# First experts' rows ahead of their weights, two weight loads moved up, and the last pair combined before the last division

## The diff under test

- The loads of `W0` and `cs` are issued behind the second of the eight pieces of `x`, no more behind the eighth.
- In an expert stage a fifth unit's rows are loaded before the loop, and in the loop each unit's rows come one step earlier, ahead of that step's expert weights in the queue.
- In the last two rounds of layer 1's attention VectorE works in another order: the sum that keeps batch 30 comes right behind its division, and the last pair is combined and gated before the last division. A new function adds the first half's product and the offset's part to the rows ahead of the division; behind the output product there are left one multiplication and one addition over half of the pair.
- GpSimd waits for its moments between scatters only in rounds that have scatters.

```diff
--- before.py
+++ after.py
@@ -454,11 +454,12 @@
         load(i)
     if n == 0:
         first_stage_loads(e, m, s)
+    load(4)
     for i in range(x.n):
+        if i + 5 < x.n:
+            load(i + 5)
         if n == 0 and 1 <= i < x.n - 4:
             expert_weights(e, m, s, i + 4)
-        if i + 4 < x.n:
-            load(i + 4)
     for k in range(4):
         e.wait_ge(Y[k], 32 * len(range(k, x.n, 4)))
 
@@ -537,8 +538,9 @@
     e.dma_start(m.VG[:, 0:P], a["w0"][:, 8 * P:9 * P]).then_inc(s.wv0, 16)
     for k in range(8):
         e.dma_start(m.XN[:, 8 * k:8 * k + 8, :], m.xv[:, 8 * k:8 * k + 8, :]).then_inc(s.x[k], 16)
-    e.dma_start(m.W0, a["w0"][:, 0:8 * P].rearrange("c (m n) -> c m n", m=8)).then_inc(s.w0, 16)
-    e.dma_start(m.cs[:], a["c_cs"]).then_inc(s.w0, 16)
+        if k == 1:
+            e.dma_start(m.W0, a["w0"][:, 0:8 * P].rearrange("c (m n) -> c m n", m=8)).then_inc(s.w0, 16)
+            e.dma_start(m.cs[:], a["c_cs"]).then_inc(s.w0, 16)
     e.wait_ge(s.zero_ready, 1)
     for k in range(8):
         e.wait_ge(s.x[k], 16)
@@ -727,7 +729,8 @@
         for n in range(10):
             if n == 5 and t + 3 < NB:
                 windows(e, m, s, t + 3)
-            slot_moment(e, s, t, n)
+            if rows:
+                slot_moment(e, s, t, n)
             if n in at:
                 i, k = rows[at.index(n)]
                 e.wait_ge(s.slots, 2)
@@ -740,6 +743,7 @@
             expert_results(e, m, s, m.x1, 1)
         for p in pairs_combined(t - 1)[1] + pairs_combined(t)[0]:
             sum_last(e, m, s, p)
+    assert pairs_combined(NB) == ([NP - 1], []) and not pairs_combined(NB - 1)[1]
 
 
 def route_consts(e, m, s, r):
@@ -1366,12 +1370,38 @@
     U = m.ZU[z]
     e.wait_ge(s.fex, p + 1)
     e.wait_ge(s.given, 2 * p + 2)
-    if p == NP - 1:
-        e.wait_ge(s.fx, p)
     e.tensor_tensor(U, U, m.SS[:, at:at + 4, :], ALU.mult).then_inc(s.taken, 1)
     e.wait_ge(s.taken, p + 1)
     e.wait_ge(s.zx[z], 16 * (p // NF + 1))
     e.tensor_tensor(m.ZX[z], U, m.ZX[z], ALU.add).then_inc(s.fx, 1)
+
+
+def offset_last(e, m, s, o):
+
+
+    p = NP - 1
+    z, at = p % NF, 4 * (p % (KEPT // 2))
+    U, X, W = m.ZU[z], m.ZX[z], m.ZE[z]
+    e.wait_ge(s.fex, p + 1)
+    e.wait_ge(s.given, 2 * p + 1)
+    o.mark(e.tensor_tensor(W[:, 0:2, :], U[:, 0:2, :], m.SS[:, at:at + 2, :], ALU.mult))
+    o.mark(e.tensor_tensor(W[:, 2:4, :], U[:, 2:4, :], bcast(m.OB, 1, 2), ALU.mult))
+    o.wait()
+    e.wait_ge(s.zx[z], 16 * (p // NF + 1))
+    e.tensor_tensor(X, W, X, ALU.add).then_inc(s.given, 1)
+
+
+def end_last(e, m, s, o):
+
+    p = NP - 1
+    z = p % NF
+    U, X, W = m.ZU[z], m.ZX[z], m.ZE[z]
+    e.wait_ge(s.o1, NB)
+    e.wait_ge(s.given, 2 * p + 2)
+    o.mark(e.tensor_tensor(W[:, 2:4, :], m.PS[6][:, 0:256].rearrange("p (c n) -> p c n", c=2), U[:, 2:4, :], ALU.mult))
+    o.wait()
+    e.wait_ge(s.fx, p)
+    e.tensor_tensor(X[:, 2:4, :], W[:, 2:4, :], X[:, 2:4, :], ALU.add).then_inc(s.fx, 1)
 
 
 def expert_dve(e, m, s, x, n, bias):
@@ -1488,13 +1518,22 @@
             end_dve(e, m, s, o, NG - 1, 1)
         if t == 6:
             next(gate)
+        if t == NB:
+            combine_last(e, m, s, o, NP - 1)
+            gate_last(e, m, s, NP - 1)
+            offset_last(e, m, s, o)
+            divide_second(e, m, s, t - 1)
+            end_last(e, m, s, o)
+            break
         if t >= 1 and t - 1 != MOE_AFTER:
             divide_second(e, m, s, t - 1)
+        if t == NB - 1:
+            keep_second(e, m, s, t - 1)
         for p in pairs_combined(t - 1)[1]:
             gate_last(e, m, s, p)
         for p in pairs_combined(t)[0]:
             combine_last(e, m, s, o, p)
-        if t >= 1 and t - 1 != MOE_AFTER:
+        if t >= 1 and t - 1 != MOE_AFTER and t < NB - 1:
             keep_second(e, m, s, t - 1)
         if t + 1 < NB:
             maxima_dve(e, m, s, t + 1, 1)
@@ -1511,8 +1550,6 @@
             combine_last(e, m, s, o, p)
         for p in pairs_combined(t)[0]:
             gate_last(e, m, s, p)
-            if p == NP - 1:
-                sum_last(e, m, s, p)
         if t == MOE_AFTER:
             expert_dve(e, m, s, m.x1, 1, lambda i: m.b2s[:, i // 8, :])
 
```

## The computation

```python
xn = layernorm(x)
s = attn0(xn)           # 16 heads of 8; causal product of two rotated score matrices, no softmax; s = y @ Wout.T
g = silu(ffn0(xn))      # 8 experts, the best 2 per token, gelu, and a shared expert; divided by the row's largest value
x = x + s * g
xn = layernorm(x)
# attn1: 16 heads, sparse pattern
attn = softmax(where(allowed, q @ k.T * sigmoid(u) / sqrt(8), -inf))
s = (attn @ v) @ o_w + o_b
# ffn1: 8 experts with a capacity of 2048 rows, the best 2 per token, relu
y = einsum('tk,tkd->td', gates * valid, gathered)
x = x + s * silu(y)
```

## Where the time went without the edit

| what | value |
|---|---|
| time, median of 3 | 1744.53 us |
| profiled execution, its own time | 1756.03 us |
| its span | 1754.8 us |
| PE busy | 1647.1 us (94%) |
| DVE busy | 982.6 us (56%) |
| ACT busy | 988.9 us (56%) |
| POOL busy | 827.7 us (47%) |
| chain that ended last, PE's share | 76% |
| mean granted TensorE clock | 0.987 |

### One profiled run, no edit

How to read it: one execution, slowest core, us unless ns; L and a number is a source line. 1 busy time by engine, 2 the same in 40 slices (tenths; PEclk the granted TensorE clock), 3 DMA queues, 4 the chain that set the end, 5 groups by cost and what they waited for, 6 DMA issues and landing times.

```text
span 1754.8 us, 49765 instructions
## 1 busy us (share of the span) xinstructions
PE 1647.1 (94%) x19349; PEld 1185.7 (68%) x19353; DVE 982.6 (56%) x2079; ACT 988.9 (56%) x2043; POOL 827.7 (47%) x906
## 2 busy tenths in 40 slices
PE   7899999999999999999999899888888999999996
PEld 5544455555547998988787566555556999996664
DVE  6688898777772222222999676444443222226785
ACT  5666666766664444444555466555455444445773
POOL 7233588777773544543122102555553555552322
PEclk9999999999999999999999999999999999999999
DMA  9900003000015777774342100111112323223433
GB/s 337 395 2 2 14 28 96 29 24 29 29 38 161 228 222 223 222 225 128 106 135 77 52 3 14 38 37 36 36 35 57 85 83 98 85 64 89 118 103 92
DMA packets 172423, 170.05 MB, mean 97 GB/s; under 512 B 20800, under 2 KB 139584, under 8 KB 169248
## 3 DMA queue, kind: packets, MB, share of 16 engines
q1 hardware_dynamic: 151440, 128.76, 24.4%
q0 software_dynamic: 16832, 34.64, 5.7%
q10 hardware_dynamic: 3920, 3.46, 0.7%
HBM read 97.16 MB, written 69.63 MB: 95 GB/s over the span
## 4 chain that ended last, share of the span: by engine, by line
PE 76%; issue 6%; DVE 5%; POOL 3%; ACT 3%; another core or an unknown queue 3%; DMA 2%; SPq 2%; ACTq 0%; DVEq 0%; POOLq 0%
PE ps L1797 12%; PE ps L1788 12%; PE ps L1591 10%; PE ps L1615 4%; PE ps L1747 4%; PE ps L1555 4%; PE ps L1719 3%; PE ps L1682 3%; PE ps L1836 3%; PE ps L1824 3%; PE ps L1751 3%; PE ps L1556 2%; PE ps L1728 2%; ACT s_PX L852 2%
## 5 line engine op out<-in xcount | busy, mean ns | idle before, releaser
L595 POOL DMA_INDIRECT xd<-s_XN,s_slots x256 | 250.9, 980 | 138.3 <-issue 73.8
L786 ACT ACTIVATE s_S<-ps 128x512 f32<-128x512 f32 x384 | 210.0, 595 | 153.0 <-PE ps L1591 142.7
L1452 DVE TENSOR_TENSOR s_PP<-ps,s_S 128x1024 f32<-128x1024 f32 x192 | 234.6, 1222 | 91.6 <-PE ps L1591 57.4
L852 ACT ACTIVATE s_PX<-ps,s_scl 128x1024 f32<-128x1024 f32 x128 | 135.6, 1110 | 204.1 <-PE ps L1728 204.1
L1591 PE MATMUL ps<-s_QM,s_KK 32*128 32x512 f32 x1536 | 244.4, 644 | 5.1 <-ACT s_S L786 4.8
L1302 DVE TENSOR_REDUCE s_RS<-ps 128x8 f32<-128x1024 f32 x128 | 150.8, 1219 | 158.2 <-remote 84.3
L612 POOL DMA_INDIRECT yd<-s_Y,s_to x142 | 135.9, 957 | 147.9 <-DVE s_to L1389 108.6
L867 ACT ACTIVATE s_HH<-ps,s_LG 128x256 f32<-128x256 f32 x284 | 123.8, 473 | 145.1 <-PE ps L1788 144.9
L628 POOL TENSOR_SCALAR_AFFINE_SELECT s_S<-s_S 128x1024 f32<-128x1024 f32 x128 | 140.5, 1098 | 125.9 <-ACT s_S L786 118.2
L612 POOL DMA_INDIRECT yd<-s_XN,s_to x128 | 122.5, 957 | 132.0 <-DVE s_to L1389 104.8
L867 ACT ACTIVATE s_XN<-ps,s_b1s 128x256 f32<-128x256 f32 x256 | 113.0, 473 | 126.4 <-PE ps L1788 122.3
(11 more groups left out here) (220 smaller groups left out, 3021.9 us busy)
## 6 DMA issues: line engine op xcount, KB each, us to landing
s_W<-in_up_w SPq DMA_DIRECT2D x71, 256.0 KB
s_W<-in_down_w SPq DMA_DIRECT2D x71, 256.0 KB
s_X<-xd SPq DMA_DIRECT2D x135, 132.0 KB
xd<-s_zero SPq DMA_DIRECT2D x16, 1056.0 KB, 18.1
s_YG<-yd SPq DMA_DIRECT2D x32, 256.0 KB, 3.7
s_XN<-yd SPq DMA_DIRECT2D x32, 256.0 KB, 4.0
yd<-s_zero SPq DMA_DIRECT2D x7, 1056.0 KB, 27.5
s_DBt<-in_down_b SPq DMA_DIRECT2D x71, 64.0 KB
```

The lines of the kernel that those rows point to most:

```text
L595: e.indirect_dma_start(out=xd, out_offset=bass.IndirectOffsetOnAxis(ap=m.slots[:, k, i:i + 1], axis=0), in_=m.XNp[:, i, 0:C + 1], in_offse ...
L786: e.mul(m.S1[u % 3][:, t * 512:(t + 1) * 512], m.PA[:, t * 512:(t + 1) * 512], 1.0 / 64.0).then_inc(s.ev1, 1)
L852: e.activation(m.PX[hp][:, 2 * half:2 * half + 2, :].rearrange("p r n -> p (r n)"), m.ps[:, (2 + 2 * half) * 512:(4 + 2 * half) * 512], AC ...
L1452: e.tensor_tensor(m.PP[u % 4][:], m.PB[u % 2], m.S1[u % 3][:], ALU.mult).then_inc(s.prod, 1)
```

## Timing with the edit

Run time stayed within half a per cent, down by 0.27%.

The kernel takes 1740.92 us (median of 7, 1738.67 to 1741.79) against 1744.53 us before (median of 7, 1742.35 to 1747.9): faster, ratio 0.9973 with a 95% interval of 0.9962 to 0.9985. The forecast was 1736.2 us; its sum was 8.4 us, and 3.6 us came, by the ratio 4.7. The measured median lies 0.4 us over the upper end of the range; by the ratio, 1739.8 us, it lies inside.

What follows compares the result with a forecast made beforehand. The prediction put all three places on the chain that sets the end: front 2 us, first experts 2 us and end 4.4 us, together 8.4 us off the kernel before, giving 1736.2 us, range 1732.5 to 1740.5.

Steps and rivals of the forecast that it cites:

- the rows: First expert stage: TensorE's transposes wait 3.4 us for rows; loaded a unit earlier, ahead of the weights, this gains 2 us.
- the end: Behind the second attention's last batch: 1.4 us from the weighing's wait, 3 us from less work after the last division.
- the front: Before the first attention's steady part: 4.00 us table wait goes, third piece of x comes 2.5 us later; gain 2 us.
- up to 1 us: Second attention's end: the offset work may delay the last division by up to 1 us, an estimate.
- The strongest way to the other side: Third piece 5 us late, front loses 2 us, weights late, last division held up, end loses its 4.4 us: 1748 us.

## Looking back

### Why the direction was right and the sum too large

The main cause of the measured gain is the expert rows loaded ahead of the weights; the main cause of its smallness is a part of the change for which the prediction had no term: GpSimd no longer waits for its moments in rounds without scatters. With the rows alone changed the kernel took 1735.36 us against 1743.27 us (ratio 0.9962); with those waits alone dropped it took 1760.27 us against 1751.74 us, 0.54% slower (0.36% to 0.71%); with the whole change but those waits kept, 1734.52 us against 1743.27 us (ratio 0.9954). The whole change stands at 0.9973, 1740.92 us against 1744.53 us. Here the two intervals overlap (0.9938 to 0.9970 and 0.9962 to 0.9985), but all executions with the waits kept, up to 1736.61 us, lie under all those of the whole change, from 1738.67 us. Without that part the forecast of 1736.2 us would have been met, 0.9954 of 1744.53 us being 1736.5 us, but by luck: the rows gave more than forecast and the end little (22.1 us against 22.3 and 23.9 us before). No run has the front or the end alone. By the ratios the change with the waits kept is worth 8.0 us and the rows alone 6.6 us, which leaves some 1.4 us for front and end together, less than the intervals are wide, where 6.4 us were forecast; what is said of these two below is read from the lengths of stages.

- **The front, forecast 2 us: right in kind, if anything too small.** The first scores start at 52.3 us, against 54.5 and 55.3 us in two profiles of before; in all traces with the loads moved up they start at 51.8 to 52.3 us, in all others at 54.5 to 56.1 us. The third piece of x came 2.28 us later, where 2.5 us were estimated from the arrival of the pieces, and the projection's 4.00 us wait for the table is gone.
- **The rows, forecast 2 us: too small.** The prediction took the sum of the listed waits, 3.4 us, as a bound. The stage got 5.4 us shorter against the second profile of before and 9.4 us against the first (271.7 and 275.7 us to 266.3 us). Late rows differ from execution to execution: the three traces with the old order of loads have 271.7 to 275.7 us, the five with the new one 266.3 to 267.4 us. Beside the waits TensorE's busy time fell, from 271.13 to 265.43 us, at a granted clock of 1.00 instead of 0.99. The bound should have come from the units: 3.73 us each where nothing is late, 71 of them make 265 us.
- **The step that failed: GpSimd's dropped waits were taken to cost nothing.** The prediction named the sums on GpSimd neither as work nor as a collision. Before, the waits held each sum back until VectorE had weighted the next pair. Without them a sum starts right behind the pair's gate, at the same time as VectorE's next weighting, and four weightings of 0.87 us take 2.93 us, until GpSimd is done. In every second round VectorE's sum that TensorE waits for comes late by it: 120.8 us for eight rounds instead of 115.2 and 115.5 us. The other order of work, the transfers, and chance from execution to execution are ruled out as causes: with the waits back in the changed kernel the eight rounds take 114.6 us, with the waits dropped in the old one 120.6 us, and with the changed kernel once more 120.7 us.
- **The end, forecast 4.4 us: the mechanism right, the gain lost to the same collision.** The weighing of batch 31 starts 1.35 us earlier behind batch 30's division (3.79 against 5.14 us), where 1.4 us were forecast. Behind the start of the last division 6.8 us follow instead of 9.3 us: 2.5 us, where 3 us were forecast, since the output product took 1.22 us instead of 0.71. TensorE had been idle for 4.19 us ahead of it, and its granted clock was 0.50, the lower of its two levels, 1.2 GHz; before, it was 1.00. But two collided weightings of 2.9 us stand ahead of the last division, and the whole stretch from batch 30's division to the end took 23.0 us against 23.9 and 22.3 us before. The "up to 1 us" that the prediction allowed for a late division was the term too small. With GpSimd's last two sums cut to 2 of 128 channels, which leaves out the rest of them, the stretch took 19.0 us: 3.3 us less than the shorter one of before, 4.9 less than the longer. The forecast of 4.4 us lies between. Putting the waits back does not free the end: it took 22.1 us, as the sums then ran beside the last pair's additions and products on VectorE, of which four additions took 3.23 us instead of 1.13. So at the end GpSimd's sums cost the gain with the waits and without them.
- **The strongest way to the other side** named late pieces of x, weights late behind rows, and rows of the last pair that hold the division up. None of them happened, though the end did give its gain back, to the collision.

Why the two engines' work collides is shown by the traces only as far as this: while GpSimd runs a sum over operands in SBUF, VectorE's weighting from SBUF to SBUF ends with the sum (1603.42 and 1603.34 us in one round), while VectorE's last reciprocal, from PSUM, takes 1.76 us beside such a sum (before) and 1.75 us without one (after). The Trainium skill, page "SBUF — State Buffer", section "Who interferes with whom", states that VectorE and GpSimd share a pair of ports, held as an exclusive lock by a GpSimd instruction or by a VectorE instruction in a two-port mode, and that a VectorE instruction with two SBUF inputs contends with a GpSimd instruction that reads SBUF. The trace agrees: 2.93 us instead of 0.87 for weightings with one tensor input, and 3.23 us instead of 1.13 for additions with two, in the run with the waits put back. That it is this lock, and not something else between the two engines, no run here isolates; nor does one show in which mode the weightings ran.

### What to carry to other kernels

A wait that looks idle can be a schedule: before taking waits from one engine, look at what it will run the moment it is free, and at what the other engines do just then. Here GpSimd's sums over SBUF cost VectorE some 2 us each time they met its work from SBUF to SBUF, and nothing beside its reciprocal from PSUM; so place such work beside the latter or in VectorE's idle time. Look for collisions as a longer instruction, since the profile lists them as busy time and as no wait. When a change has several parts, time the parts: here one part alone measured 6.6 us by the ratio and the whole 4.7 us.

### What the runs showed of the hardware that was not expected

- Four VectorE weightings of 128x128 took 2.90 to 2.94 us instead of 0.86 to 0.87 us beside a GpSimd sum of two steps (1.26 to 1.28 and 1.32 to 1.34 us); GpSimd's own steps took 1.27 us alone, so that VectorE bore nearly all of it.
- Where the sum met additions and products with two inputs in SBUF, both sides were held up: 3.23 us instead of 1.13 on VectorE, 1.42 and 1.59 us instead of 1.27 on GpSimd.
- The kernel before, unchanged, took 1743.27 us on one chip and 1751.74 us on another; the difference is about twice what the change is worth, so that only ratios from one chip can be compared.
